# Two of eight half-chunks of the shared expert moved from the setup to the tail of a fused attention and MoE kernel

**Profiler page.** The page is one execution under the profiler, slowest core; times in us unless marked ns, Lnnn a source line. Parts: engine busy times, 40 slices in busy tenths (PEclk is TensorE's granted clock), DMA queues, the critical chain, the costliest instruction groups (busy, mean ns, idle before and its releaser), DMA issues.

```text
span 1027.0 us, 23345 instructions
## 1 busy us (share of the span) xinstructions
PE 959.8 (93%) x8871; PEld 707.3 (69%) x8871; DVE 876.1 (85%) x1730; ACT 676.7 (66%) x1077; POOL 631.0 (61%) x593
## 2 busy tenths in 40 slices
PE   3999989899999999999999999999999999999964
PEld 2675567567676767687777677777768677768643
DVE  5668738899999998998999898988898989898892
ACT  1243447676766677868778867787876877886731
POOL 0320438889898966666658566748575856766711
PEclk9999999999999999999999999999999999999996
DMA  9401105443434354454444344435434535433540
GB/s 262 102 1 47 51 12 146 106 107 95 108 98 101 101 135 111 104 135 119 104 126 124 97 126 107 119 82 143 104 98 118 127 85 133 112 97 96 147 125 22
DMA packets 77952, 108.66 MB, mean 106 GB/s; under 512 B 15853, under 2 KB 46445, under 8 KB 77712
## 3 DMA queue, kind: packets, MB, share of 16 engines
q1 hardware_dynamic: 72768, 104.50, 39.3%
q0 software_dynamic: 5072, 2.67, 1.9%
HBM read 31.61 MB, written 11.36 MB: 42 GB/s over the span
## 4 chain that ended last, share of the span: by engine, by line
PE 72%; DVE 16%; POOL 4%; issue 4%; ACT 2%; DMA 1%; SPq 1%; POOLq 0%; DVEq 0%; ACTq 0%
PE PS L545 19%; PE PS L737 19%; PE PS L770 18%; PE PS L540 6%; DVE PS L1336 3%; PE PS L588 3%; PE PS L591 3%; PE PS L598 3%; DVE U L1336 2%; DVE PS L1329 2%; POOL U L1439 1%; DVE SM L1361 1%; DVE U L1300 1%; POOL xe_d L1471 1%; PE PS L561 1%
## 5 line engine op out<-in xcount | busy, mean ns | idle before, releaser
L737 PE MATMUL PS<-Qt,Kt 64*128 64x256 f32 (+1 forms) x2560 | 276.8, 366 | 13.5 <-POOL Qt L1442 9.4
L737 PEld LDWEIGHTS PS<-Qt,Kt 64*128 64x128 f32 x2560 | 229.7, 188 | 52.9 <-POOL Qt L1442 11.3
L916 ACT ACTIVATE U<-PS 128x1024 f32<-128x1024 f32 x144 | 140.9, 1023 | 62.5 <-PE PS L737 58.7
L1439 POOL TENSOR_TENSOR U<-U,consts 128x512 f32<-128x512 f32 x96 | 126.2, 1315 | 45.5 <-DMA U<-U 45.5
L770 PE MATMUL PS<-U 128*64 128x256 f32 (+1 forms) x1344 | 139.8, 349 | 0.2 <-ACT U L912 0.2
L1461 POOL TENSOR_SCALAR_AFFINE_SELECT U<-U 128x256 f32<-128x256 f32 x128 | 61.8, 560 | 102.9 <-ACT U L841 102.6
L770 PEld LDWEIGHTS PS<-U 128*64 128x64 f32 x1344 | 93.2, 137 | 40.2 <-issue 5.7
L1507 POOL TENSOR_TENSOR U<-U,SM 128x1024 f32<-128x1024 f32 x32 | 72.2, 2257 | 68.0 <-DVE SM L1356 68.0
L1336 DVE SCALAR_TENSOR_TENSOR PS<-U,ES,PS 128x512 f32<-128x512 f32 x144 | 108.4, 752 | 4.7
L1300 DVE SCALAR_TENSOR_TENSOR U<-PS,U 128x768 f32<-128x768 f32 x96 | 88.3, 952 | 26.2 <-PE PS L737 23.9
L841 ACT ACTIVATE U<-U,negG 128x256 f32<-128x256 f32 (+1 forms) x256 | 98.7, 455 | 5.6 <-DMA U<-H_d 5.3
(11 more groups left out here) (177 smaller groups left out, 1890.7 us busy)
## 6 DMA issues: line engine op xcount, KB each, us to landing
G<-U SPq DMA_DIRECT2D x512, 64.0 KB
U<-U SPq DMA_DIRECT2D x192, 128.0 KB
U<-H_d SPq DMA_DIRECT2D x32, 512.0 KB
Kt<-Kt SPq DMA_DIRECT2D x32, 256.0 KB, 3.9
U<-in_w SPq DMA_DIRECT2D x21, 256.0 KB
acc<-in_x SPq DMA_DIRECT2D x4, 512.0 KB, 5.5
ye_d<-G SPq DMA_DIRECT2D x4, 512.0 KB, 8.0
U<-ye_d SPq DMA_DIRECT2D x4, 512.0 KB, 5.3
```

The lines of the kernel that those rows point to most:

```text
L737: mm = te.matmul(bank[:, 256 * n:256 * n + 256 - lo], Kt[u % 2][(ki + hd) % 2][rows, 128 * j:128 * j + 128], Qt[p % 2][m // 2][rows, 256 * ...
L916: s.activation(A[n % NA], PS[:, first:first + 1024], ACT.Square, scale=0.125, bias=GUARD).then_inc(a_so, 1)
L1439: g.tensor_tensor(sw, sw, sinT[:, cols], ALU.mult).then_inc(made, 1)
```

**Old kernel.**

| | before |
|---|---|
| time, median of 3 runs | 1029.54 us (1028.38 to 1030.29) |
| profiled execution: span | 1027.0 us |
| TensorE (PE) busy | 959.8 us, 93% |
| VectorE (DVE) busy | 876.1 us, 85% |
| ScalarE (ACT) busy | 676.7 us, 66% |
| GpSimd (POOL) busy | 631.0 us, 61% |
| chain that ended last, by engine | PE 72%, DVE 16%, POOL 4%, issue 4%, ACT 2% |
| granted TensorE clock, 40 slices, in tenths | 9 in all but the last, there 6 |

**Computes.**

```python
def _L0_ffn_ref(x, ln_g, ln_b, Wr, W1, W3, W2, W1s, W3s, W2s):
    h = _layernorm(x, ln_g, ln_b).reshape(Tn, D)          # 4096 x 128
    ...                                                   # 7 routed experts, top 2
    shared = jax.nn.silu(h @ W1s) * (h @ W3s) @ W2s       # 128 -> 512 -> 128
    out = routed + SHARED_SCALE * shared
    return out.reshape(Bx, Sx, D)
x = L0_attn_x
xn = _layernorm(x, axis=-1)
x = x + _L0_attn_ref(xn, ...) + _L0_ffn_ref(xn, ...)
```

**Patch.** Six half-chunks (`NSH`) stay in the setup. The last two (`NTAIL`) keep their normalised, transposed tokens in a place of their own (`HX`, for which two regions of `U` move by 256 columns), load the three weights again (`sload`), and run in the list of pair 31: `sup` are the products up, their SiLU and their gate, `sdn` the products down and the add. The waits that counted eight half-chunks count six in the setup.

```diff
+NTAIL = 2
+NSH = 8 - NTAIL
-            ... ("up", 33.04, 24.16, 6.2, 8, 4), ("down", 66.9, 24.8, 6.12, 8, 2),
+            ... ("up", 33.04, 24.16, 6.2, NSH, 4), ("down", 66.9, 24.8, 6.12, NSH, 2),
...
+PE_AT = [(24.50, "sup", 0), (24.60, "sup", 1), ..., (25.20, "sup", 7), (40.80, "sup", 8), ..., (41.50, "sup", 15),
+         (41.50, "sdn", 0), (58.90, "sdn", 1), (34.43, "max", 0), ..., (51.85, "fin", 0), (58.3, "fin", 1), (59.31, "wp", 0),
...
+ACT_AT = [(31.70, "sup", 0), ..., (32.00, "sup", 3), (43.80, "sup", 4), ..., (44.10, "sup", 7), ...
+DVE_AT = [(27.00, "sup", 0), ..., (27.30, "sup", 3), (37.90, "sup", 4), ..., (38.20, "sup", 7), (38.60, "sdn", 0),
+          (49.00, "sdn", 1), (23.72, "fold", 0), (27.44, "max", 0), (49.5, "wp", 0), ...
+SP_AT = [(2.0, "sload", 0), ...
...
+    if kind in ("sload", "sup", "sdn"):
+        return p == 31
...
+        HX = [U[:, 6144 + 512 * i:6656 + 512 * i] for i in range(NTAIL)]
+        TW = [U[:, 512 * i:512 * i + 512] for i in range(3)]
+        TG = [[RAWk[:, 0:512], RAWk[:, 512:1024], SWPk[:, 0:512], SWPk[:, 512:1024]],
+              [Kt[0][i][:, 512 * j:512 * j + 512] for i in range(2) for j in range(2)]]
...
                     elif b < 4:
-                        pe.wait_ge(a_silu, 32)
-                        pe.wait_ge(v_gt, 32)
+                        pe.wait_ge(a_silu, 4 * NSH)
+                        pe.wait_ge(v_gt, 4 * NSH)
...
+                elif kind == "sup":                       # TensorE
+                    c, n = divmod(job[2], 8)
+                    f, w = divmod(n, 2)
+                    pb = bank_of(job)
+                    pe.wait_ge(s_tw, 48)
+                    te.matmul(pb[:, :], TW[w][:, 128 * f:128 * f + 128], HX[c], start=True, stop=True).then_inc(p_su, 1)
+                elif kind == "sdn":
+                    c = job[2]
+                    pb = bank_of(job)
+                    for q in range(4):
+                        for f in range(4):
+                            pe.wait_ge(v_su, 4 * c + f + 1)
+                            mm = te.matmul(pb[:, 128 * q:128 * q + 128], TG[c][f][:, 128 * q:128 * q + 128],
+                                           TW[2][:, 128 * f:128 * f + 128], start=f == 0, stop=f == 3)
+                    mm.then_inc(p_sn, 1)
...
                 if un < 3:                                # ScalarE, decays
-                    ac.wait_ge(p_sd, 8)
-                    ac.wait_ge(p_cb, 32)
+                    ac.wait_ge(p_sd, NSH)
+                    ac.wait_ge(p_cb, 4 * NSH)
...
+                elif kind == "sup":                       # ScalarE
+                    c, f = divmod(job[2], 4)
+                    ac.wait_ge(p_su, 8 * c + 2 * f + 1)
+                    ...
+                    s.activation(TG[c][f], P[BANK["sup", 31, 8 * c + 2 * f]][:, :], ACT.Silu).then_inc(a_su, 1)
...
+                elif kind == "sup":                       # VectorE
+                    c, f = divmod(job[2], 4)
+                    ve.wait_ge(p_su, 8 * c + 2 * f + 2)
+                    ve.wait_ge(a_su, 4 * c + f + 1)
+                    v.tensor_tensor(TG[c][f], TG[c][f], P[BANK["sup", 31, 8 * c + 2 * f + 1]][:, :], ALU.mult).then_inc(v_su, 1)
+                elif kind == "sdn":
+                    ...
+                    v.tensor_tensor(acc[:, o:o + 512], P[BANK[job]][:, :], acc[:, o:o + 512], ALU.add).then_inc(v_add, 1)
```

More of the change, by code:

```diff
@@ L40 @@
 PE_FIRST = [("xt", 22, 28.59, 4.36, 4, 2), ("gate", 31.08, 28, 0.97, 4, 2), ("ht", 32.16, 28.14, 5.08, 4, 2),
[1 row of a table removed]
+            ("rt", 41.4, 27.8, 1.12, 4, 2), ("up", 33.04, 24.16, 6.2, NSH, 4), ("down", 66.9, 24.8, 6.12, NSH, 2),
             ("wv", 134.1, 0, 0, 1, 1), ("wpe", 138.72, 1, 0, 2, 1), ("cs", 132.53, 0, 0, 1, 1),
@@ L44 @@
             ("k", 147.14, 4.08, 0, 2, 1), ("q", 167.45, 4, 0, 2, 1), ("v", 159.28, 4.43, 0, 2, 1)]
-ACT_FIRST = [("xt", 22.31, 28.84, 4.68, 4, 2), ("ht", 37.33, 28.36, 3.36, 4, 2), ("silu", 39.95, 23.79, 6.11, 8, 4),
+ACT_FIRST = [("xt", 22.31, 28.84, 4.68, 4, 2), ("ht", 37.33, 28.36, 3.36, 4, 2), ("silu", 39.95, 23.79, 6.11, NSH, 4),
              ("wv", 130.05, 0, 0, 1, 1), ("wp", 143.43, 1.04, 0, 2, 1), ("ex", 117.57, 0, 0, 1, 1),
@@ L48 @@
              ("k", 151.74, 4.33, 0, 2, 1), ("q", 190.18, 4, 0, 2, 1), ("v", 163.14, 3.92, 0, 2, 1)]
-DVE_FIRST = [("norm", 4.77, 29.15, 0.82, 4, 30), ("gate", 39.97, 24.16, 6.28, 8, 4), ("add", 83.46, 24.04, 0, 8, 1),
+DVE_FIRST = [("norm", 4.77, 29.15, 0.82, 4, 30), ("gate", 39.97, 24.16, 6.28, NSH, 4), ("add", 83.46, 24.04, 0, NSH, 1),
              ("hl", 110.14, 0, 0, 1, 1), ("one", 132.74, 0, 0, 1, 1), ("forget", 117.51, 0.77, 0, 44, 1),
@@ L55 @@
               ("q", 232.63, 8.35, 0, 2, 1)]
-PE_AT = [(34.43, "max", 0), (19.9, "y", 0), (23.88, "y", 1), (51.85, "fin", 0), (58.3, "fin", 1), (59.31, "wp", 0),
+PE_AT = [(24.50, "sup", 0), (24.60, "sup", 1), (24.70, "sup", 2), (24.80, "sup", 3), (24.90, "sup", 4), (25.00, "sup", 5), (25.10, "sup", 6), (25.20, "sup", 7), (40.80, "sup", 8), (40.90, "sup", 9), (41.00, "sup", 10), (41.10, "sup", 11), (41.20, "sup", 12), (41.30, "sup", 13), (41.40, "sup", 14), (41.50, "sup", 15), (41.50, "sdn", 0), (58.90, "sdn", 1), (34.43, "max", 0), (19.9, "y", 0), (23.88, "y", 1), (51.85, "fin", 0), (58.3, "fin", 1), (59.31, "wp", 0),
          (59.72, "wp", 1), (1.41, "xe", 0), (10.46, "up", 0), (14.9, "up", 1), (15.75, "up", 2), (32.48, "up", 3),
@@ L59 @@
          (-27.24, "k", 0), (-27.14, "k", 1), (-19.3, "q", 0), (-12.17, "q", 1), (-11.98, "v", 0), (9.3, "v", 1)]
-ACT_AT = [(12.8, "nt", 0), (27.18, "nt", 1), (-3.54, "decay", 0), (-3.53, "decay", 1), (5.4, "decay", 2),
+ACT_AT = [(31.70, "sup", 0), (31.80, "sup", 1), (31.90, "sup", 2), (32.00, "sup", 3), (43.80, "sup", 4), (43.90, "sup", 5), (44.00, "sup", 6), (44.10, "sup", 7), (12.8, "nt", 0), (27.18, "nt", 1), (-3.54, "decay", 0), (-3.53, "decay", 1), (5.4, "decay", 2),
           (10.31, "decay", 3), (23.4, "y", 0), (31.69, "y", 1), (54.54, "fin", 0), (55.63, "fin", 1),
@@ L66 @@
           (14.9, "weigh", 3)]
-DVE_AT = [(23.72, "fold", 0), (27.44, "max", 0), (49.5, "wp", 0), (54.22, "wp", 1), (27.9, "sum", 0),
+DVE_AT = [(27.00, "sup", 0), (27.10, "sup", 1), (27.20, "sup", 2), (27.30, "sup", 3), (37.90, "sup", 4), (38.00, "sup", 5), (38.10, "sup", 6), (38.20, "sup", 7), (38.60, "sdn", 0), (49.00, "sdn", 1), (23.72, "fold", 0), (27.44, "max", 0), (49.5, "wp", 0), (54.22, "wp", 1), (27.9, "sum", 0),
           (32.03, "var", 0), (34, "root", 0), (34.29, "root", 1), (37.4, "root", 2), (28.36, "up", 4),
@@ L79 @@
 SP_FIRST = [("row", 0), ("swapk", 0), ("swapq", 0), ("keys", 0)]
-SP_AT = [(-1.59, "rows", 0), (8.46, "rows", 1), (9.68, "rows", 2), (11.17, "rows", 3), (-29.72, "swapk", 0),
+SP_AT = [(2.0, "sload", 0), (-1.59, "rows", 0), (8.46, "rows", 1), (9.68, "rows", 2), (11.17, "rows", 3), (-29.72, "swapk", 0),
          (-25.73, "swapq", 0), (-11.27, "keys", 0), (-14.53, "row", 0), (-10.6, "weights", 0), (4.79, "weights", 1)]
@@ L248, in block_program @@
         AX_ = sb("AX", 1024 * (NA - 6))
-        NU = 25920
+        NU = 26176
         U = sb("U", NU)
@@ L266, in block_program @@
         SWPk = take(1024)
-        take = carve(6912)
+        take = carve(7168)
         Vt = [take(1024) for _ in range(2)]
@@ L275, in block_program @@
         HR = take(1024)
-        EXPERTS = 21248
+        EXPERTS = 21504
         take = carve(EXPERTS)
@@ L298, in block_program, with hidden @@
         wv_ = take(512)
+        def hidden(half):
+            return HX[half - NSH] if half >= NSH else hT[:, 512 * half:512 * half + 512]
         hn_v = hn.rearrange("p (k c) -> p k c", c=HS)
@@ L302, in block_program @@
         P = [PS[:, 512 * i:512 * i + 512] for i in range(8)]
-        s_c, s_ct, s_w, s_hd, s_z, s_zy, s_sc, s_ye, s_out, s_wp, s_ws, s_ew, s_xe, s_hr = sems(
-            "s_c s_ct s_w s_hd s_z s_zy s_sc s_ye s_out s_wp s_ws s_ew s_xe s_hr")
+        s_c, s_ct, s_w, s_hd, s_z, s_zy, s_sc, s_ye, s_out, s_wp, s_ws, s_ew, s_xe, s_hr, s_tw = sems(
+            "s_c s_ct s_w s_hd s_z s_zy s_sc s_ye s_out s_wp s_ws s_ew s_xe s_hr s_tw")
         s_x = [sem(f"s_x{i}") for i in range(4)]
@@ L312, in block_program @@
             "p_xt p_gate p_ht p_rt p_ca p_cb p_sd p_wv p_wpe p_cs p_hc p_tt p_cn")
-        p_s, p_av, p_q, p_k, p_v, p_max, p_y, p_fin, p_wp, p_xe, p_up, p_dn = sems(
-            "p_s p_av p_q p_k p_v p_max p_y p_fin p_wp p_xe p_up p_dn")
+        p_s, p_av, p_q, p_k, p_v, p_max, p_y, p_fin, p_wp, p_xe, p_up, p_dn, p_su, p_sn = sems(
+            "p_s p_av p_q p_k p_v p_max p_y p_fin p_wp p_xe p_up p_dn p_su p_sn")
         a_xt, a_ht, a_silu, a_wv, a_wp, a_ex, a_hs, a_es, a_e1 = sems(
             "a_xt a_ht a_silu a_wv a_wp a_ex a_hs a_es a_e1")
-        a_so, a_sd, a_rq, a_rk, a_v, a_d, a_nt, a_y, a_ysq, a_yt, a_xet, a_esilu, a_ye = sems(
-            "a_so a_sd a_rq a_rk a_v a_d a_nt a_y a_ysq a_yt a_xet a_esilu a_ye")
```

(53 more changed lines are left out.)

**Effect.** New time over old: 0.9953, so close to no change.

The changed kernel took 1024.91 us (median of 4, 1024.01 to 1027.59), the kernel before, timed beside it, 1029.82 us (median of 4). The ratio is 0.9953 with a 95% interval of 0.9936 to 0.9970, so it is faster by 0.3 to 0.6%.

What follows compares the result with a forecast made beforehand. The prediction took TensorE's shared-expert products to bound the start, then POOL's rotated queries, and in-order waits for banks to bound the tail. 11.5 - 1 - 5.8 = 4.7 us won gave 1024.8 us, range 1019.5 to 1030.0.

Steps and rivals of the forecast that it cites:

- the start: Setup up to the first attention score: six half-chunks instead of eight start the scores 11.5 us earlier, near 132.1.
- the tail: End of the kernel, where the last two half-chunks now run: it loses 5.8 us in all.
- the rotated queries become the limit: Before the first score: POOL's rotation of the queries, no longer TensorE's last shared-expert product, sets the start, near 132.1 us.
- the 0.91 us of waiting: POOL before rotating the queries: scatters hold it until 0.91 us before it began, so only 0.91 us is won.
- the forecast's 123: Setup: with six half-chunks TensorE ends the shared expert near 123 us, then idles some 9 us before the scores.
- A slow clock behind the idle time: TensorE after idling some 9 us before the scores: a slow clock may cost 1 us.
- the last maximum: Tail: the eighth up product waits for a bank VectorE frees after its fold; the last pair's maximum comes 1.6 us late.
- the last transposes: Tail: last up product waits for a bank, first down product (3.84 us) follows; transposes start some 4.8 us late.
- the second product down: Tail, between last transposes and projection: 3.84 us less the 0.78 of waiting there now, 3.1 us more.
- a projection at full clock: Last projection: a busier TensorE may keep its clock, 3.71 us instead of 5.82, so 2.1 us back.
- The way to a slower kernel: Tail at slow clock loses 12 us, start gives only 9: 1032.5 us; chance of over 0.2% slower 0.18.
- POOL, ScalarE and VectorE simply move along: From the first scores onward: these engines shift with the start's 11.5 us; only 1 us, for a slow clock, is deducted.

Runs made afterwards that it cites:

- the second measurement: The changed kernel, unaltered, timed once more beside the kernel before: 1026.41 us against 1029.53, ratio 0.9965 (0.9950 to 0.9980).

**Why the prediction was right or wrong.**

The forecast was 4.7 us won, 1024.8 us; the kernel won 4.9, 1024.91 us. The direction holds, and the terms of the start and of the tail hold within 0.8 us. What the forecast put between them failed, and that the sum is met within 0.2 us is luck. The lead at a pair, below, is how much earlier than in the kernel before the maximum of that pair is reduced, each read in one profiled execution.

**The main cause.** The first scores of the attention waited for the last product of the shared expert, at 143.67 us; with two of eight half-chunks gone they start at 131.58, and everything behind them moves with them. With the front alone (six half-chunks in the setup, nothing in the tail) the kernel took 1021.4 us against 1029.0 before, 7.6 less. The tail then takes a part of it back: with all eight half-chunks in the setup and the two run once more in the tail it took 1034.2 us, 5.3 more than before.

**The start: right, 0.6 us too small.** The forecast said that the rotated queries become the limit, at 132.1 us, 11.5 us earlier. They did, at 131.58: the first score shows a wait of 6.36 us for POOL. Besides the 0.91 us of waiting that the forecast counted, POOL's scatters, which wait for VectorE, ended 0.57 us earlier. TensorE itself ended later than the forecast's 123, at 125.2, because its last product waited 2.66 us for VectorE and took 5.47 us instead of 3.84; so it idled for 6.4 us and not for 9, and nothing hung on it. With only one half-chunk moved, TensorE's last product ended at 133.2 and the scores started at 133.14; the second one brings that product forward by 8.0 us more and the scores by 1.6.

A slow clock behind the idle time was given 1 us. The granted clock was in fact 0.58 between 131.0 and 138.3 us, and 40 score products took 6.69 us where they take 4.12 to 4.38 at full clock. Yet TensorE went on to its next work 6.6 us after the first score, and 6.4 us after it in the kernel before. There ScalarE computed its first decay factors behind the first scores, and the second group of scores waited 2.00 us for it:

```profile
145.18 2.18 ACT L841 ACTIVATE U<-U,negG 128x256 f32<-128x256 f32 x6
...
148.32 1.83 PE L737 MATMUL PS<-Qt,Kt 64*128 64x256 f32 x16 [2.00 <-ACT U L916]
```

In the changed kernel they were ready ahead of the first score:

```profile
127.31 2.18 ACT L882 ACTIVATE U<-U,negG 128x256 f32<-128x256 f32 x6
```

By pair 1 the lead was 0.6 less than at the first score; two kernels with the whole shared expert in the setup lose 1.7 and 1.8 us there against the same execution of before, so this is no more than the spread of executions.

**The tail: right in its order, 5.0 instead of 5.8 us.** The forecast had the last maximum 1.6 us late (it was 2.2: the lead fell from 6.51 to 4.28), the last transposes 4.8 us late in all (5.3), 3.1 us for the second product down between them and the projection (1.8, mainly because the transposes themselves took 1.04 instead of 1.94), and 2.1 us back for a projection at full clock (2.1: 3.71 instead of 5.82). The granted clock of the end was 1.00 where it had been 0.63. The way to a slower kernel that the forecast named, a tail at the low clock, came about only for its first 2.6 us (0.50 from 997.8 to 1000.4). With one half-chunk moved the end was at the low clock: TensorE idled for 5.31 us, and the projection took 6.46 us.

**What failed: that POOL, ScalarE and VectorE simply move along.** The forecast carried the lead of the start unchanged to the tail, but for 1 us. It fell on the way: 11.1 us in pair 6, 6.5 in pair 8; 8.2 in pair 17, 5.3 in pair 18; 6.5 in pair 30. Both drops are in both executions of the changed kernel and with the front alone, not in the kernel that moves one half-chunk, and not in the kernel before with the new places of its buffers (1029.2 against 1029.0 us).

At the first drop, in pair 7, a step of VectorE that reads two operands from SBUF begins at the start of POOL's product and takes 2.49 us instead of 0.70. VectorE's keys for the scores come late by it, TensorE waits 2.38 us for them, and its next 24 products take 3.90 us instead of 2.23, at a granted clock of 0.57. With the sum that releases POOL moved behind that step, the step took 0.75, the lead fell by 0.6 instead of 4.5 us, and the kernel took 1023.2 us against 1026.4 for the unmoved one beside it. This cause is shown.

At the second drop, between the maxima of pair 17 and pair 18, ScalarE waits 2.48 us for the row of decays that a DMA brings, and TensorE then waits 0.88 and 0.44 us for VectorE and ScalarE. The wait is there, with 1.36 to 2.48 us, in all four profiled executions with six half-chunks in the setup, which take 27.3 to 28.1 us from the one maximum to the other; in the four without the drop it is 0.10 us at most, and they take 25.2 to 25.4. This is read from the traces; no run takes the wait away. A second long step of VectorE, 2.33 us in pair 18, begins 0.13 us behind POOL's product, but behind the drop, and costs next to nothing: up to pair 19 the lead falls by 0.14 us.

The page "SBUF — State Buffer" of the Trainium skill, section "SBUF: two separate sides", says that VectorE with two SBUF inputs and a GpSimd instruction that reads SBUF share a port pair, which the one that starts first holds for its whole instruction while the other stands. The traces agree, in both directions: VectorE's step took 2.49 us beside a product of POOL of 1.90, and ended 0.56 us behind it; POOL's product took 2.29 where VectorE began 0.16 us before it, and ended 1.75 us behind VectorE.

So the sum came out right with a term missing. In the profiled execution, 12.1 less 0.6 at the start, less 5.0 net in the pairs, less 5.0 in the tail leaves 1.5, which is the difference of the spans; that execution is the longest of its four. In the medians, 4.9 us are left (3.1 in the second measurement). With 12.1 us at the first score (12.9 in the second measurement) and 5.0 in the tail (4.9), that leaves 2.2 to 4.9 us lost between the two, an estimate from medians and single executions, where the forecast allowed 1. The start and the tail, together 1.4 us better than forecast, covered this only by chance. Why VectorE's step in pair 7 begins 0.13 us later against the reciprocal than with one half-chunk moved or none, and why the row of decays in pair 17 comes late, is left open.

**What to carry to other kernels.**

Work that is moved off the start is worth what the next input allows: here one half-chunk brought 10.5 us at the first score and the second 1.6 more, while the second cost the tail 2.3 us (5.0 against 2.7) and came with two drops of the lead between the pairs, and the kernel with one moved was 4 to 5 us faster. Idle time of an in-order engine is free only if nothing that follows waits in its list or for its banks: the tail had 9 us of idle TensorE, and work put into it still delayed the end by 5.0 us. In pair 7, where VectorE and POOL start on the same signal, a shift of 0.13 us went with a change of the engine that stood, so a gain at the start must be followed along marks in the whole trace before it is counted at the end.

**What the runs showed of the hardware that was not expected.**

One three-operand step of VectorE (128x512) took 0.70 us when it began 0.16 us before POOL's product and 2.49 us when both began within 0.04 us; the product took 2.29 and 1.90 us in the two cases. The records of their starts do not tell who goes first: VectorE's start is written 0.03 us ahead of POOL's in the long case. In 22 of the 32 pairs of the changed kernel's profiled execution VectorE begins 0.16 to 0.17 us ahead and POOL's product takes 2.28 to 2.29 us, so most pairs stand this close to the other case.

A gap of 2.38 us on TensorE (2.40 in one run), after a stretch at a granted clock of 1.00, was followed by four microseconds at 0.57, in all three executions with that gap; after gaps of 0.46 and 1.17 us the same score products ran at full speed. The length of the gap alone does not tell: in the kernel before, one of 2.00 us (ahead of 148.32) was followed by 1.00, and one of 1.99 us (ahead of 965.84) by 0.50 between 967.5 and 969.5, with 40 score products in 5.65 us. At the other end, work that kept TensorE occupied from 997.8 us on, but for one gap of 1.55 us, gave 2.1 us back on the projection at the end (3.71 instead of 5.82). The Trainium skill's page "TensorE: Matmul & The Clock Gate", section "Part 1: The HAM clock gate", names two levels, 1.2 and 2.4 GHz; the trace agrees, since stretches at 1.00 and at 0.50 of full speed both stand in it, and a mean of 0.57 is what a stretch mostly at the lower one gives.
